# Gating stage of a fused attention kernel: small operands in PSUM, `lin_lo` on GpSimd, reordered casts, norms by one power each

## The edit

- The outputs of several small VectorE steps (the cosines, the eight largest, the total and its inverse, the normalised `sim`) and ScalarE's `gexp` are placed in PSUM banks that are not yet in use there, instead of SBUF.
- `lin_lo` is formed by GpSimd in one instruction of 384 columns, ahead of the four `w3_lo`, instead of by VectorE in three of 128; the three projections wait for it as a whole.
- The norms are computed as max(square, 1e-24) to the power -0.5, one power on GpSimd each, in place of a root, a maximum and a reciprocal; the token's square is 128 var / (var + 1e-5). The scaling of the logits is one instruction over all tiles and the subtraction of the sigmoid another, instead of one with both per tile.
- ScalarE casts both halves of the transposed `xn` and `lin_hi` ahead of the expert weights, and takes the gate's exponential after the second part of them instead of after the fourth.
- TensorE: fewer warming matmuls, and the second projection stands ahead of `y(0, 0)`.

The diff, cut to its core (the rest are declarations of tiles and semaphores):

```diff
...
@@ -168,6 +165,13 @@
         a_ps, b_ps, c_ps, d_ps = g_ps = [ctx.enter_context(nc.psum_tensor(f"g_ps{n}", [P, 512], F32))
                                          for n in range(4)]
 
+
+        small = [0, NT * E, NT * E + 8 * NT, NT * E + 9 * NT, NT * E + 10 * NT,
+                 (NT + 1) * E + 10 * NT]
+        cosines, top8, total, total_inv, sim_unit = (out_ps[:, a:b] for a, b in zip(small, small[1:]))
+        cosines, top8 = (t.rearrange("p (i n) -> p i n", i=NT) for t in (cosines, top8))
+        gexp = b_ps[:, 0:NT * E].rearrange("p (i n) -> p i n", i=NT)
+
         def banks(i):
 
             return y_ps if i == NT - 1 else (c_ps, d_ps, b_ps)
...
@@ -361,15 +364,20 @@
                 pool.wait_ge(var_ready, n + 1)
                 g.tensor_tensor(rstd[:, tiles], var_eps[:, tiles], neg_half[:, tiles], ALU.pow).then_inc(rstd_ready, 1)
 
-            def sim_root():
-
-                pool.wait_ge(sim_norm_read, 1)
-                g.tensor_tensor(sim_n[:, 1:2], sim_n[:, 0:1], half[0:E, 0:1], ALU.pow).then_inc(sim_root_ready, 1)
-
-            def deviation_sum():
-
-                pool.wait_ge(var_sum_ready, 1)
-                g.tensor_tensor(dev_sum[:, :], var_sum[:, :], half[:, :], ALU.pow).then_inc(dev_sum_ready, 1)
+            def sim_inverse():
+
+                pool.wait_ge(sim_guarded, 1)
+                g.tensor_tensor(sim_n[:, 1:2], sim_n[:, 0:1], neg_half[0:E, 0:1], ALU.pow).then_inc(sim_inv_ready, 1)
+
+            def length_inverse():
+
+                pool.wait_ge(ratio_step, 2)
+                g.tensor_tensor(length_inv[:, :], ratio[:, 1, :], neg_half[:, :], ALU.pow).then_inc(length_ready, 1)
+
+            def lin_low():
+
+                pool.wait_ge(lin_hi_ready, 1)
+                g.tensor_tensor(lin_lo[:, :], lin_w, lin_hi[:, :], ALU.subtract).then_inc(lin_lo_ready, 1)
 
             def w3_low(n):
 
@@ -429,9 +437,10 @@
 
 
             inverse_deviation(0)
-            sim_root()
+            sim_inverse()
             inverse_deviation(1)
-            deviation_sum()
+            length_inverse()
+            lin_low()
             w3_low(0)
             w3_low(1)
             w3_low(2)
@@ -471,8 +480,11 @@
             act.dma_start(gate_pack[:, :], gate_in).then_inc(gate_loaded, 16)
             act.wait_ge(gate_loaded, 16)
             a_.activation(sig[:, 0, :], gates, ACT.Exp, scale=-1.0).then_inc(gates_exp, 1)
-            act.wait_ge(lin_loaded, 16)
-            a_.activation(lin_hi[:, :], lin_w, ACT.Copy).then_inc(lin_hi_ready, 1)
+
+            def lin_high():
+
+                act.wait_ge(lin_loaded, 16)
+                a_.activation(lin_hi[:, :], lin_w, ACT.Copy).then_inc(lin_hi_ready, 1)
 
             def cast_masks():
                 act.wait_ge(out_w_loaded, 16)
...
@@ -599,12 +611,13 @@
 
 
             xt_high(0)
+            lin_high()
+            xt_high(1)
             w3_high(0)
-            xt_high(1)
             w3_high(1)
+            gate_exp()
             w3_high(2)
             w3_high(3)
-            gate_exp()
             elu_exp(0)
             elu_relu(0)
             elu_exp(1)
@@ -689,18 +702,30 @@
                 dve.wait_ge(mv_ready, (n + 1) * NT // 2)
                 v.tensor_scalar(var_eps[:, tiles], mv[:, tiles, 1], LN_EPS, None, ALU.add).then_inc(var_ready, 1)
 
-            def sum_variance():
-                dve.wait_ge(mv_ready, NT)
-                v.tensor_scalar(var_sum[:, :], mv[:, :, 1], float(D), None, ALU.mult).then_inc(var_sum_ready, 1)
+            def variance_inverse():
+
+                dve.wait_ge(var_ready, 2)
+                v.reciprocal(var_inv[:, :], var_eps[:, :]).then_inc(var_ready, 1)
+
+            def length_squared():
+
+                dve.wait_ge(var_ready, 3)
+                v.scalar_tensor_tensor(out=ratio[:, 0, :], in0=mv[:, :, 1], scalar=float(D), in1=var_inv[:, :],
+                                       op0=ALU.mult, op1=ALU.mult).then_inc(ratio_step, 1)
+
+            def length_guard():
+                dve.wait_ge(ratio_step, 1)
+                v.tensor_scalar(ratio[:, 1, :], ratio[:, 0, :], NORM_EPS * NORM_EPS, None, ALU.max).then_inc(ratio_step, 1)
 
             def sim_square():
 
                 dve.wait_ge(gate_loaded, 16)
                 v.tensor_tensor(sim_sq[:, :], sim, sim, ALU.mult).then_inc(sim_sq_ready, 1)
 
-            def sim_norm():
+            def sim_guard():
                 dve.wait_ge(sim_norm_ready, 1)
-                v.tensor_copy(sim_n[:, 0:1], y_ps[2][0:E, 0:1]).then_inc(sim_norm_read, 1)
+                v.tensor_scalar(sim_n[:, 0:1], y_ps[2][0:E, 0:1], NORM_EPS * NORM_EPS, None, ALU.max)\
+                 .then_inc(sim_guarded, 1)
 
             def sigmoid_sum():
                 dve.wait_ge(gates_exp, 1)
@@ -710,18 +735,9 @@
                 dve.wait_ge(sig_step, 1)
                 v.reciprocal(sigmoid[:, :], sig[:, 1, :]).then_inc(sig_step, 1)
 
-            def sim_guard():
-
-                dve.wait_ge(sim_root_ready, 1)
-                v.tensor_scalar(sim_n[:, 2:3], sim_n[:, 1:2], NORM_EPS, None, ALU.max).then_inc(sim_step, 1)
-
-            def sim_inverse():
-                dve.wait_ge(sim_step, 1)
-                v.reciprocal(sim_n[:, 3:4], sim_n[:, 2:3]).then_inc(sim_step, 1)
-
             def sim_diagonal():
-                dve.wait_ge(sim_step, 2)
-                v.tensor_scalar(sim_diag[:, :], ident[0:E, 0:E], sim_n[:, 3:4], None, ALU.mult).then_inc(sim_diag_ready, 1)
+                dve.wait_ge(sim_inv_ready, 1)
+                v.tensor_scalar(sim_diag[:, :], ident[0:E, 0:E], sim_n[:, 1:2], None, ALU.mult).then_inc(sim_diag_ready, 1)
 
             def normalise(i):
                 dve.wait_ge(rstd_ready, i // (NT // 2) + 1)
...
@@ -747,44 +763,25 @@
                 v.tensor_tensor(xt_lo[:, cols], g_ps[n][:, 0:T // 2], xt_hi[:, cols], ALU.subtract)\
                  .then_inc(xt_lo_ready, 1)
 
-            def length(n):
-
-                if n == 0:
-                    dve.wait_ge(rstd_ready, 2)
-                    dve.wait_ge(dev_sum_ready, 1)
-                    v.tensor_tensor(nrm[:, 0, :], dev_sum[:, :], rstd[:, :], ALU.mult).then_inc(nrm_step, 1)
-                elif n == 1:
-                    dve.wait_ge(nrm_step, 1)
-                    v.tensor_scalar(nrm[:, 1, :], nrm[:, 0, :], NORM_EPS, None, ALU.max).then_inc(nrm_step, 1)
-                else:
-                    dve.wait_ge(nrm_step, 2)
-                    v.reciprocal(nrm[:, 2, :], nrm[:, 1, :]).then_inc(nrm_step, 1)
-
-            def lin_low(n):
-                cols = slice(n * D, (n + 1) * D)
-                dve.wait_ge(lin_hi_ready, 1)
-                v.tensor_tensor(lin_lo[:, cols], lin_w[:, cols], lin_hi[:, cols], ALU.subtract)\
-                 .then_inc(lin_lo_ready, 1)
-
-
-            top_relu, busy, total, inv = top8[:, :, 0], *(gmax[:, k, :] for k in range(3))
-            weight = gate_sb[:, 1, :, :]
+            top_relu = top8[:, :, 0]
             mine = logits[:, :, 0:E]
 
+            def scale_cosines():
+
+                dve.wait_ge(logits_ready, 1)
+                dve.wait_ge(length_ready, 1)
+                v.tensor_tensor(cosines, y_ps[1][:, 0:NT * E].rearrange("p (i e) -> p i e", e=E),
+                                over_e(length_inv[:, :]), ALU.mult).then_inc(cosines_ready, 1)
+
             def gate_logits():
 
-                dve.wait_ge(logits_ready, 1)
-                dve.wait_ge(nrm_step, 3)
+                dve.wait_ge(cosines_ready, 1)
                 dve.wait_ge(sig_step, 2)
-                for i in range(NT):
-                    last = v.scalar_tensor_tensor(out=logits[:, i, 0:E], in0=y_ps[1][:, i * E:(i + 1) * E],
-                                                  scalar=nrm[:, 2, i:i + 1], in1=sigmoid[:, :],
-                                                  op0=ALU.mult, op1=ALU.subtract)
-                last.then_inc(logits_read, 1)
+                v.tensor_tensor(mine, cosines, over_i(sigmoid[:, :]), ALU.subtract).then_inc(logits_set, 1)
 
             def find_largest():
 
-                dve.wait_ge(logits_read, 1)
+                dve.wait_ge(logits_set, 1)
                 dve.wait_ge(sentinels_set, 1)
                 for i in range(NT):
                     last = v.max(top8[:, i, :], logits[:, i, 0:E + 1])
@@ -792,18 +789,18 @@
 
             def gate_argument():
                 dve.wait_ge(gate_step, 1)
-                v.scalar_tensor_tensor(out=gate_sb[:, 0, :, :], in0=mine, scalar=0.0, in1=over_e(top_relu),
+                v.scalar_tensor_tensor(out=gate_arg[:, :, :], in0=mine, scalar=0.0, in1=over_e(top_relu),
                                        op0=ALU.max, op1=ALU.subtract).then_inc(gate_arg_ready, 1)
 
             def find_idle():
 
                 dve.wait_ge(gate_step, 1)
-                v.tensor_scalar(busy, top_relu, 0.0, -BIG, ALU.is_gt, ALU.mult).then_inc(gate_step, 1)
```

(85 more changed lines are left out.)

## The program it belongs to

```python
xn = layernorm(x)                                          # no scale, no shift
# gating: 16 experts
logits = normalize(xn, -1) @ normalize(sim_matrix, 0) - sigmoid(gates)
#   normalize(v) = v / max(sqrt(sum(v * v)), 1e-12)
gated  = relu(logits)
mask   = gated > 0; where a token has none: the two largest logits
rw     = softmax(where(mask, gated, -inf), -1)             # [tokens, 16]
# soft attention with weights mixed per token
q, k, v = (einsum('bte,bted->btd', rw, einsum('btc,ecd->bted', xn, w))
           for w in (q_proj, k_proj, v_proj))              # y products, 16 x 192 columns
attn   = softmax(causal(q @ k.T / 8)) @ v
ffn    = einsum('bted,edc->btc', attn[:, :, None, :] * rw[..., None], o_proj)
# linear attention, 16 heads of 8
q, k = elu(xn @ Wq + bq) + 1, elu(xn @ Wk + bk) + 1;  v = xn @ Wv + bv
lin  = (running sum of q (k v)) / (running sum of q k + 1e-6) @ Wo + bo
out  = x + lin + ffn
```

## Where the time went without the edit

| | before |
|---|---|
| executions timed | 67.78, 68.79, 171.53 us |
| profiled execution, span of its slowest core (core 5) | 66.4 us |
| spans of the eight cores in it | 64.0 to 66.4 us |
| mean granted TensorE clock, median of the cores of a die | 0.948 and 0.961 |
| PE / DVE / ACT / POOL busy | 85% / 79% / 58% / 62% |

### Profiler output for the unedited kernel

One profiled execution on the slowest core, in us unless ns is written; L12 is line 12 of the kernel. 1 busy time (PEld: TensorE's weight loads), 2 busy tenths in 40 slices (PEclk: granted clock), 3 DMA queues, 4 the chain that ended last, 5 costly groups with the idle time before them and its releaser, 6 DMA issues.

```text
span 66.4 us, 1604 instructions; the slowest of 8 cores (64.0 to 66.4 us)
## 1 busy us (share of the span) xinstructions
PE 56.6 (85%) x591; PEld 41.2 (62%) x591; DVE 52.8 (79%) x150; ACT 38.3 (58%) x93; POOL 41.3 (62%) x46
## 2 busy tenths in 40 slices
PE   4959999995059997995999999999968999999930
PEld 4947577362024573662956858667747689999920
DVE  2849659999889499999888999999839997818820
ACT  2410465829295779999972294898722795860000
POOL 6918919998014699879969967106696199093000
PEclk9999999999985699999999999999999999999999
DMA  0638999920000211000002699999500000000031
GB/s 0 188 76 193 279 276 326 398 82 0 0 0 11 33 27 17 0 0 0 6 19 64 74 122 212 238 228 222 112 10 0 0 10 0 0 0 0 10 118 39
DMA packets 4375, 5.63 MB, mean 85 GB/s; under 512 B 1408, under 2 KB 2560, under 8 KB 4368
## 3 DMA queue, kind: packets, MB, share of 16 engines
q1 hardware_dynamic: 4224, 5.43, 33.7%
q10 hardware_dynamic: 144, 0.10, 0.5%
HBM read 5.09 MB, written 0.29 MB: 81 GB/s over the span
## 4 chain that ended last, share of the span: by engine, by line
PE 27%; DMA 21%; DVE 14%; ACT 7%; issue 5%; SPq 4%; DVEq 0%
DMA rw_spread<-rw_rows 18%; PE out_ps L1357 6%; SPq L334 4%; PE g_ps L1343 3%; PE g_ps L1367 3%; PE y_ps L1118 2%; ACT y_tmp L564 2%; DMA rw_rows<-rw_t 2%; DVE top L806 2%; PE y_ps L1120 2%; PE y_ps L1119 2%; DVE acc_v L893 2%; DVE q_groups L850 2%; PE g_ps L1336 2%; ACT q_groups L518 2%
## 5 line engine op out<-in xcount | busy, mean ns | idle before, releaser
L388 POOL TENSOR_TENSOR acc_s<-acc_s,y_tmp 128x384 f32<-128x384 f32 x13 | 13.3, 1023 | 9.6 <-ACT y_tmp L564 9.2
L1118 PE MATMUL y_ps<-w_hi,xt_hi 128*128 128x384 f16 x32 | 11.2, 351 | 3.5 <-DVE acc_v L893 3.5
L564 ACT ACTIVATE y_tmp<-y_ps,rw 128x192 f32<-128x192 f32 x26 | 9.5, 420 | 4.6 <-PE y_ps L1120 4.5
L1120 PE MATMUL y_ps<-w_hi,xt_lo 128*128 128x384 f16 x32 | 11.2, 349 | 0.0
L1119 PE MATMUL y_ps<-w_lo,xt_hi 128*128 128x384 f16 x32 | 11.0, 345 | 0.0
L413 POOL TENSOR_TENSOR mixed_lo<-mixed,mixed_hi 128x512 f16<-128x512 f32 x6 | 6.9, 1160 | 3.8 <-ACT mixed_hi L586 3.8
L897 DVE SCALAR_TENSOR_TENSOR acc_v<-y_ps,rw,acc_v 128x192 f32<-128x192 f32 x22 | 8.0, 408 | 1.3 <-PE y_ps L1120 1.2
L1130 PE MATMUL y_ps<-warm_bf 128*32 128x128 bf16 x64 | 7.7, 307 | 0.9 <-POOL warm_bf L349 0.9
L1130 PEld LDWEIGHTS y_ps<-warm_bf 128*32 128x32 bf16 x64 | 6.3, 141 | 2.5 <-issue 1.6
L378 POOL TENSOR_TENSOR w_lo<-stage,w_hi 128x768 f16<-128x768 f32 x4 | 6.7, 1694 | 1.6 <-ACT w_hi L486 1.6
L1118 PEld LDWEIGHTS y_ps<-w_hi,xt_hi 128*128 128x128 f16 x32 | 3.3, 102 | 5.9 <-DVE acc_v L893 4.3
(11 more groups left out here) (183 smaller groups left out, 151.1 us busy)
## 6 DMA issues: line engine op xcount, KB each, us to landing
rw_spread<-rw_rows SPq DMA_DIRECT2D x4, 512.0 KB, 10.8
stage<-w_in SPq DMA_DIRECT2D x4, 384.0 KB, 8.1
out_pack<-out_pack_in SPq DMA_DIRECT2D x1, 776.0 KB, 10.4
x<-x_in SPq DMA_DIRECT2D x2, 128.0 KB, 3.6
lin_pack<-lin_pack_in SPq DMA_DIRECT2D x1, 256.0 KB, 5.8
out<-out_sb SPq DMA_DIRECT2D x1, 192.0 KB, 2.2
v_blocks<-v_ones SPq DMA_DIRECT2D x8, 18.0 KB, 1.9
gate_pack<-gate_pack_in ACTq DMA_DIRECT2D x1, 99.0 KB, 3.3
```

The lines of the kernel that those rows point to most:

```text
L388: g.tensor_tensor(acc_s[:, i, :, :], acc_s[:, i, :, :], y_tmp[:, count % TMP, :, :], ALU.add)\
L564: a_.activation(dst, bank[:, u * W3:(u + 1) * W3], ACT.Copy, scale=rw[:, i, 2 * p + u:2 * p + u + 1]).then_inc(y_read["S"], 1)
L1118: t_.matmul(dst, lh, rh, start=True, stop=False)
L1120: last = t_.matmul(dst, ll, rh, start=False, stop=True)
```

## Timing with the edit

The edit saved 5.2% of the run time.

The changed kernel takes 64.73 us (median of 64.57, 64.46, 64.90, 66.91) against 68.5 us for the kernel before on the same chip: ratio 0.948, 95% interval 0.942 to 0.955. The profiled execution took 64.57 us; its slowest core, core 1, spans 62.8 us, the eight cores 60.3 to 62.8. In some executions, of either kernel, the cores of one die are granted a lower clock and the time is some per cent longer; every ratio here is formed without those, so it can differ a little from the quotient of two medians.

A forecast was written before the change was run, and what follows sets the result against it. The prediction took VectorE's chain to `rw`, held by GpSimd's `w3_lo`, to bound the first reads of `y`. 2.65 + 0.8 less about 0.3 gives 3.1 us off 68.3: 65.2 us, range 63.6 to 67.2.

The forecast's parts named there:

- `rw` near 13.5 us instead of 18.2: VectorE's chain from logits to routing weights: with the holds removed and logits earlier, `rw` is written near 13.5 us, not 18.2.
- The gate's logits were forecast near 10.3: TensorE's gate logits, ready at 11.5 but read at 13.19, come near 10.3 with nine warming matmuls fewer and `xt_hi` first.
- Not all of VectorE's gain is usable: ScalarE's last cast, 12.8 to 13.6, and three 0.68 us steps let it read `y` only from about 15.7, not 18.27.
- a term of 2.65: Gain at ScalarE's first read of `y`, equal to its two waits of 1.32 and 1.33 us.
- 0.8 us won back behind it: Stretch at clock 0.71 behind TensorE's bank wait, ScalarE busy 3.64 of 5 us: about 0.8 us partly won back.
- 0.3 us lost on the way: Later stages, `rw` spread through DRAM to the end, move by the shift, less about 0.3 us lost in waits.
- `w3_lo`, started later: GpSimd pays 0.9 us for `lin_lo`, so the last `w3_lo` ends near 16.8 and holds `y(0, 6)` there.
- The rival: SBUF-only steps held 1.6 us each under `w3_lo`, TensorE starved, clock low longer: 68.5 us; within 2% 0.10, slower 0.03.

## Looking back

### Why the prediction was right, and where its terms were not

The prediction was faster by 3.1 us, to 65.2 us; measured were 64.73 us and a ratio of 0.948. The main cause is the one it named. VectorE's small instructions with their inputs in SBUF were held until the GpSimd instruction running beside them had ended, one of the four `w3_lo` of 1.66 us that form the low halves of the expert weights. So the routing weights `rw`, and with them the first reads of the products `y`, came late. With the four `w3_lo` cut into eight of 0.91 us and nothing else touched, the three long VectorE steps fell from 1.10, 1.63 and 1.60 us to 0.37, 0.91 and 0.88, and the kernel took 0.956 (0.938 to 0.974) of its time. With the small tiles in PSUM and `lin_lo` on GpSimd as the only edits, `rw` was written at 15.64 us instead of 18.17, ScalarE first read `y` at 15.53 instead of 18.14 (mean of the cores), and the ratio was 0.974 (0.960 to 0.987). With the change complete but its small tiles back in SBUF, steps of 64 columns took 1.08 to 1.39 us again and the ratio was 0.980 (0.962 to 0.997) instead of 0.948.

The Trainium skill, page "SBUF — State Buffer", section "Who interferes with whom", says that a VectorE instruction with two SBUF inputs contends with a GpSimd instruction that reads SBUF, that one in a two-port mode contends with GpSimd too, and that whoever comes second is blocked for the whole of the other's instruction. By that rule the steps with two SBUF inputs are held, and the norm's maximum, with one SBUF input and an SBUF output, if it runs in a two-port mode, which no trace here shows. The traces agree: in the changed kernel, under a running `w3_lo`, the four-column reduction took 0.23 us and each MATCH_REPLACE8 0.17, while a two-input step of 128x512, a sum for the linear attention, took 1.48 us under an addition of GpSimd, and 0.68 where nothing held it.

Point by point:

- `rw` near 13.5 us instead of 18.2: 13.36 on the slowest core. The gate's logits were forecast near 10.3, and were read at 10.15. The forecast counted nine warming matmuls fewer ahead of them; the lists have thirteen fewer. Not all of the 4.8 us is holds: with the new lists of ScalarE and TensorE alone the logits came 3.2 us earlier already.
- Not all of VectorE's gain is usable, because ScalarE's own casts and three activations end at 15.7: right in kind. `rw` gained 4.8 us, the first read of ScalarE 2.46 (18.27 to 15.81), against a term of 2.65. The time itself owes something to luck: the last cast started at 13.35 us, not 12.8, behind a wait of 0.89 for its DMA, and the three activations followed each other every 0.57 us, not every 0.68. The kernel before with only the tiles in PSUM and `lin_lo` on GpSimd, though its `rw` is 2.3 us later than the changed kernel's, reaches the same first read within 0.2 us (mean of the cores 15.53 against 15.37).
- 0.8 us won back behind it, from the stretch of low clock: this is the term that was mis-sized. From the first read to the copy of `rw` for its spread over the partitions, 13.51 us became 11.56, a gain of 1.95. About 0.7 goes with the clock: the four cores of the kernel before whose granted clock was 1.00 from 20 to 25 us needed 12.80 to 12.84, and core 5, at 0.71, 13.51. The other 1.25 us were not foreseen. They go with `k_t`, the transposed k of the linear attention, for whose transposes ScalarE has to wait. On the four cores at full clock `k_t` was held (1.48 us instead of 0.68), ended 4.4 us behind ScalarE's first read, and ScalarE waited 0.59 to 0.60 us for the transposes and about 0.2 behind, which is 0.8 of the 1.25 us (the rest is not assigned); on core 5 it wasn't held, and ScalarE's waits there, 1.5 us in all, were for TensorE at its low clock. In the changed kernel `k_t` ended 3.0 to 3.2 us behind the first read on every core, and ScalarE waited for nothing. The changed kernel with TensorE's old list has both cases in one execution: seven cores with `k_t` at 3.1 to 3.4 us and a span of 11.54 to 11.59, and one, where `k_t` and the like sum ahead of it were both held in full (1.49 and 1.34 us), with 4.4 us and 12.81. Removing the holds in the gating alone left 12.81 between the two points as the mean, the new lists alone 12.97, ScalarE's old list in the changed kernel 12.80. `rw` being early is not enough: with ScalarE's old list one core had it 2.3 us ahead of ScalarE, and still took 12.80, since VectorE waited 1.28 us for TensorE. No run took away the hold on `k_t` by itself.
- 0.3 us lost on the way: also too small. From the copy of `rw` to the mixing that the spread holds, 17.47 us became 18.22: the last part of the spread through DRAM was sent off 1.1 us sooner behind the copy, but took 13.91 us instead of 12.12. Why it took longer is not shown. The two errors cancel in part: 2.46 + 1.95 - 0.75 is 3.66 us, and with 0.06 lost behind it the span fell by 3.6, from 66.4 to 62.8; the forecast was 3.1. The mean of the cores agrees: 2.77 + 1.46, less 0.65 lost behind the copy, is 3.58 of 65.12 us.
- `w3_lo`, started later, was to hold the seventh product, `y(0, 6)`, near 16.8: it ended at 16.47, and `y(0, 6)` started only at 17.73, so it held nothing.
- The rival, that the marking of the two largest would be held in turn and starve TensorE, did not come: each mark is a load of eight values and a pass over 25 columns, and the passes ran at 0.17 us each under `w3_lo`.

The reordering is no ornament. The new lists of ScalarE and TensorE alone gave 0.974 (0.961 to 0.987), the tiles in PSUM with `lin_lo` on GpSimd alone 0.974 (0.960 to 0.987). That their product, 0.948, is the change to the third digit is chance, with intervals of 1.3 points to either side. The lists by themselves bring the logits 3.2 us earlier on the slowest core, of which 0.9 is left at `rw` behind holds of 0.88 to 1.60 us; the removed holds by themselves bring ScalarE's first read, but not the shorter span behind it. The new norms were not tried alone; with the old ones and the new lists their steps take 0.16 and 0.17 us and precede the logits, so little can hang on them.

### What to carry to other kernels

A VectorE instruction that is far longer than its size and ends where a GpSimd instruction ends is held, not slow: put one of its inputs in an idle PSUM bank, or cut GpSimd's long instruction in two, which here cost GpSimd 0.6 us, and brought 4.4% (interval 2.6 to 6.2). Moving such a chain earlier without that can move it into other holds: here of 3.2 us at the logits 0.9 were left at `rw`. When a chain is shortened, follow the second engine to its own floor, and then look for what it waits for next: here the next wait, for `k_t`, went with 1.25 us, about a third of the gain.

### What the runs showed of the hardware

- Between two back-to-back GpSimd instructions VectorE gets in one or two short steps and is then held again: in the kernel before with both lists new the exponential's argument took 0.21 us at 12.30, between a step held for 1.30 us and one held for 1.60.
- TensorE's granted clock is recorded as 1.00 from 1 us on in the trace of the changed kernel (core 1), yet its first matmuls of 512 columns start 0.42 us apart (10.35, 10.77, 11.20), which is 1.2 GHz, and in the kernel with its tiles back in SBUF (core 0), whose record says 0.50 for 8 to 11 us, they start just as far apart; behind 11.3 us there they are 0.21 apart, at a recorded 1.00. In the changed kernel's trace the record of the first 11 us is not to be taken for the clock.
